# Products of zeros ahead of the recurrence's stages in the first six steps of a chunked delta-rule layer

## The edit

A small class issues products of an SBUF tile of zeros with itself (128 x 128 by 512 columns, bf16) into the bank that the stage has just opened. The real products of the stage follow with `start=True` on what they write. The counts are per stage: the first number for step 0, the second for steps 1 to 5, and none from step 6 on.

```diff
+class Turning:
+    def __init__(self, pe, still, counts, steps):
+        self.pe, self.still, self.counts, self.steps = pe, still, counts, steps
+
+    def __call__(self, stage, s, bank):
+        first, later = self.counts.get(stage, (0, 0))
+        for _ in range(first if s == 0 else later if s < self.steps else 0):
+            self.pe.matmul(bank[:], self.still[:, 0:P], self.still[:], start=True, stop=True)
...
+        "still": ctx.enter_context(nc.sbuf_tensor("still", [P, BANK], BF16)),
...
+            pool.memset(k["still"][:], 0.0)
             pool.memset(k["ident"][:], 0.0)
...
+CD_TURNING = {"turn_x": (0, 0), "turn_qk": (16, 1), "gram": (0, 0), "kS": (1, 1), "solve0": (1, 1), "carry1": (1, 1), "solve1": (1, 1), "carry2": (1, 1), "solve2": (1, 1), "carry3": (1, 1), "solve3": (1, 1), "o": (1, 1), "dS": (1, 1)}
+CD_TURNING_STEPS = 6
...
+            turning = Turning(pe, k["still"], CD_TURNING, CD_TURNING_STEPS)
...
                 dst = open_bank(s, "qkT")
+                turning("turn_qk", s, dst)
                 pe.wait_ge(N["kn_ready"], seq(s))
...
                 dst = open_bank(s, "kS", "qkT")
+                turning("kS", s, dst)
...
                     dst = open_bank(s, f"solve{b}", f"carry{b}" if b else "kS")
+                    turning(f"solve{b}", s, dst)
...
                     dst = open_bank(s, f"carry{b}", f"solve{b - 1}")
+                    turning(f"carry{b}", s, dst)
...
                 dst = open_bank(s, "o", f"solve{BLOCKS - 1}")
+                turning("o", s, dst)
...
                 dst = open_bank(s, "dS")
+                turning("dS", s, dst)
```

More of the change, by code:

```diff
@@ L2204, in turn_x @@
                 dst = open_bank(s, "xT")
+                turning("turn_x", s, dst)
                 for lane in range(LANES):
@@ L2226, in gram @@
                 dst = [open_bank(s, "G0", "qkT"), open_bank(s, "G1")]
+                turning("gram", s, dst[0])
                 for r in range(PAIRS):
```

## The computation

```python
def step(S, xs):
    qi, ki, ui, wi = xs
    attn = jnp.where(tri_lo, qi @ jnp.swapaxes(ki, -1, -2), 0.0)
    u_i = ui - wi @ S
    o = qi @ S + attn @ u_i
    return (S + jnp.swapaxes(ki, -1, -2) @ u_i, o)
```

## The kernel as it stood

| | value |
|---|---|
| time, median of 3 runs | 973.1 us (966.48 to 975.96) |
| the profiled execution's own time | 974.67 us |
| its span on the slowest core, core 3 | 972.7 us |
| spans of cores 0 to 7 | 957.4, 946.9, 971.2, 972.7, 951.7, 949.6, 952.0, 954.6 us |
| mean granted TensorE clock of cores 0 to 7 | 0.846, 0.853, 0.833, 0.821, 0.861, 0.862, 0.856, 0.858 |
| busy share of the span on core 3 | TensorE 83%, VectorE 60%, ScalarE 40%, GpSimd 28% |
| first instruction of the last phase on core 3 | 576.27 us |
| first matmul of the last phase on core 3 | 582.34 us |
| TensorE's idle time before that matmul | 38.87 us |

### One profiled run, no edit

The page is one execution under the profiler, slowest core; times in us unless marked ns, Lnnn a source line. Parts: engine busy times, 40 slices in busy tenths (PEclk is TensorE's granted clock), DMA queues, the critical chain, the costliest instruction groups (busy, mean ns, idle before and its releaser), DMA issues. The chain is left out here.

```text
span 972.7 us, 16777 instructions; the slowest of 8 cores (946.9 to 972.7 us)
## 1 busy us (share of the span) xinstructions
PE 802.8 (83%) x6088; PEld 664.6 (68%) x6088; DVE 581.9 (60%) x1801; ACT 390.9 (40%) x863; POOL 274.9 (28%) x490
## 2 busy tenths in 40 slices
PE   3697999999999988455988308989899999998876
PEld 2576887878787867345877306777677787776765
DVE  0477488676767575543336753658877687776420
ACT  1242353626262624334553101153455446536541
POOL 2022231212121212102752010215444353454430
PEclk9799999888888889667565655566789999998998
DMA  6100001010101010028986787620303113000000
GB/s 171 57 1 1 23 12 44 12 44 12 44 11 33 12 34 11 33 75 192 178 156 107 115 132 195 183 55 2 82 3 81 50 44 84 12 1 23 11 22 11
DMA packets 127585, 57.71 MB, mean 59 GB/s; under 512 B 88784, under 2 KB 126480, under 8 KB 127248
## 3 DMA queue, kind: packets, MB, share of 16 engines
q1 hardware_dynamic: 127504, 56.63, 25.3%
HBM read 38.69 MB, written 17.92 MB: 58 GB/s over the span
## 5 line engine op out<-in xcount | busy, mean ns | idle before, releaser
L409 POOL TENSOR_TENSOR a_shift<-a_mean_var,a_eps 128x2 f32<-128x2 f32 x32 | 6.5, 204 | 310.9 <-DVE a_mean_var L673 310.9
L690 DVE SCALAR_TENSOR_TENSOR a_cv<-a_raw,a_taps,a_cv 128x256 f32<-128x256 f32 x144 | 68.1, 546 | 8.2 <-ACT a_cv L556 7.3
L1781 POOL TENSOR_TENSOR c_stats<-c_l2sq,half 128x16 f32<-128x16 f32 x16 | 46.7, 2921 | 74.4 <-DVE c_l2sq L2055 74.4
L2347 PE MATMUL c_bank<-c_moe_xT,c_moe_w 128*128 128x256 f32 x256 | 63.4, 400 | 1.1 <-ACT c_moe_xT L1937 1.1
L770 PE MATMUL a_bank<-a_w,a_hidden 128*128 128x256 f32 x256 | 61.9, 404 | 1.6 <-ACT a_hidden L538 1.6
L883 PE MATMUL a_bank<-a_turned,a_w 128*128 128x256 f32 x256 | 61.4, 402 | 1.3 <-ACT a_turned L494 1.3
L2364 PE MATMUL c_bank<-c_moe_w,c_moe_hidden 128*128 128x256 f32 x256 | 59.8, 385 | 0.0
L770 PEld LDWEIGHTS a_bank<-a_w,a_hidden 128*128 128x128 f32 x256 | 51.0, 202 | 12.1 <-ACT a_hidden L538 4.7
L883 PEld LDWEIGHTS a_bank<-a_turned,a_w 128*128 128x128 f32 x256 | 51.1, 202 | 9.3 <-ACT a_turned L494 1.8
L1862 ACT ACTIVATE c_u<-c_bank 32x256 f32<-32x256 f32 x64 | 24.0, 375 | 82.0 <-PE c_bank L2254 81.3
L2347 PEld LDWEIGHTS c_bank<-c_moe_xT,c_moe_w 128*128 128x128 f32 x256 | 49.6, 200 | 9.1 <-ACT c_moe_xT L1937 1.3
(11 more groups left out here) (303 smaller groups left out, 1990.0 us busy)
## 6 DMA issues: line engine op xcount, KB each, us to landing
c_moe_w<-in_moe_w SPq DMA_DIRECT2D x2, 2048.0 KB, 14.6
a_x<-in_x SPq DMA_DIRECT2D x8, 256.0 KB, 4.2
a_w<-in_w SPq DMA_DIRECT2D x2, 1024.0 KB, 9.8
scratch_xb<-a_xb SPq DMA_DIRECT2D x8, 256.0 KB, 2.4
scratch_q<-a_qkv_rows SPq DMA_DIRECT2D x8, 256.0 KB, 2.8
scratch_k<-a_qkv_rows SPq DMA_DIRECT2D x8, 256.0 KB, 3.2
scratch_v<-a_qkv_rows SPq DMA_DIRECT2D x8, 256.0 KB, 3.2
i_qk<-scratch_q SPq DMA_DIRECT2D x16, 128.0 KB, 4.4
```

The lines of the kernel that those rows point to most:

```text
L690: ins = dve.scalar_tensor_tensor(cv[s][:, n, c], raw[s][:, n, c, j:j + TOK], taps[:, n, c, j:j + 1], cv[s][:, n, c], ALU.mult, ALU.add)
L1781: pool.tensor_tensor(stats[s % SLOTS][:, :, 0, :, 3], l2sq[s % SLOTS][:].rearrange("p (s h) -> p h s", s=SRC), k["half"][:].rearrange("p ( ...
L2347: ins = pe.matmul(dst[:, n * TOK:(n + 1) * TOK], moe_w1[:, ch, m * P:(m + 1) * P], moe_xT[:, ch], start=(ch == 0), stop=(ch == C - 1))
```

## Expected

The prediction took TensorE at half clock to bound the last phase's first steps; net gains of about 2 us in three steps and perhaps 3 in three make 15, taken as 11: 962 us, 945 to 984 in 8 of 10 cases.

## Measured

New time over old: 1.0099, so slower.

With the products of zeros the kernel took 977.75 us (median of 10 runs, 973.3 to 1002.38), the kernel before 967.92 us (10 runs, 963.23 to 975.96). The ratio is 1.0099, with a 95% interval of 1.006 to 1.0138: the change made the kernel slower by about 1%, although TensorE's clock rose.

The account below looks back on a forecast made before the run.

Parts of the forecast that it names:

- TensorE is the bound there, at half clock: First steps of the last phase: TensorE bounds, busy 5.00 of 5 us at clock 0.50; one step lasts 13.2 us.
- The sixteen products at the start are nearly free: Step 0, ahead of the first transposes: sixteen products, some 5 to 7 us, run while first keys are awaited.
- A step whose clock rises saves 5 of its 13 us of TensorE work and pays 2.8 us: Steps 0 to 5: 5 us saved less 2.8 us for eleven products, net about 2 us, in later three perhaps 3.
- The clock stays up for most of the stretch: First six steps of the last phase: 15 us gained if the clock stays up throughout, 11 us taken for occasional falls.
- The strongest way to the other side: In the stages: clock stays 0.50, 65 products add 29 us, about 1002 us; chance of slower by over 1% 0.24.

## Afterwards

### Why the prediction was wrong

The forecast was 962 us against a measured 973.1 us before, 11 us faster; measured were 977.75 against 967.92 us, about 10 us slower. The main cause of the slowdown: in the eight steps from the first keys-by-state product on, the zero products took 23.6 us of TensorE's time and TensorE waited 4.4 us longer, while the higher clock shortened the real products by only 18.7 us. That is 9.3 us more, on the six cores whose records are complete, and everything after these steps is unchanged at 137.7 us. With the sixteen products at the start alone, the same eight steps took 128.3 us, as in the kernel before (128.2 us); with the products in the stages alone they took 141.3 us.

- *TensorE is the bound there, at half clock.* Right for the first steps of the kernel before: core 3 was busy 118.0 of 129.0 us at a clock of 0.63. The step of 13.2 us that the forecast took for one at half clock ran at 0.63; steps wholly at 0.50 took 14.9 us. TensorE was also taken to stay the bound once faster, and in the later steps it did not. The kernel before shows this by itself: from step 5 to step 6 its core 6 took 17.1 us at a clock of 0.65, with TensorE busy for 16.6 us, and its core 7 took 17.0 us at 0.90, with TensorE busy for 13.0 us.
- *The sixteen products at the start are nearly free.* Right: they run while the first keys are awaited, and from the phase's first GpSimd instruction to the first keys-by-state product it took 8.6 us instead of 9.5 us.
- *A step whose clock rises saves 5 of its 13 us of TensorE work and pays 2.8 us, a net 2 us in each of the first three steps and 3 us in each of the next three.* **This is the step that failed, together with the next.** The saving came to 18.7 us, 3.1 us for each of the six steps with products. The price was 23.6 us, 3.9 us a step, 0.37 us a product instead of 0.25, and longer waits, which the sum put at nothing, came to 0.7 us a step. At a clock of 1.00 the price was near the forecast, 3.1 us for eleven products: a product of 512 columns costs 0.32 us when a product on 32 columns of the array follows it, 0.22 us ahead of a full-width one. At half clock it is 0.53 and 0.40 us. In steps 4 to 6 the gain was missing even at full clock: the intervals at 1.00 were 16.2, 16.8 and 16.9 us, together 1.6 us less than the kernel before took on the average (51.5 us), where the forecast had 9 us.
- *The clock stays up for most of the stretch.* It rose from 0.65 to 0.77 only, and it fell back to 0.50 on every core, at places where TensorE then carried zero products at half clock: one step took 20.9 us on core 1 against 13.0 us on core 2. In steps 1 to 3, where the forecast had a gain of 6 us, the average went from 46.4 to 51.9 us, while the fastest interval of any core for each of them adds up to 39.2 us, at clocks of 0.92 to 1.00. So where the clock held, the intervals show about the gain of the forecast (7.2 us, an estimate, since no core had the three in a row), and where it fell they reached 17.1, 21.0 and 24.4 us. Over all eight steps the fastest intervals add up to 118.3 us, which as an estimate of the best case is 9.9 us under the average of the kernel before and not 15. What makes one core fall and another not stays open. With two products in each stage the clock was 0.89 and the stretch 133.8 us, 3.5 us less than with one, but still 5.6 us over the kernel before: the clock was nearly held, and the time of the products took the gain. Whether one product a stage would pay if the clock held throughout is not shown; no run had that.
- *The strongest way to the other side: one product a stage does not hold the clock, 1002 us.* It had the direction and half the mechanism. The clock did rise, and gave 18.7 us back; 24 us of product time were near the 29 us that it named.

The same products in steps 8 to 13, where the clock was 1.00 without them, cost 12 us in the stretch from step 8 to step 15: 0.19 us for each of the 64 that lie in it. So they have a price even where the clock never falls. Issued ahead of the stage's wait for data instead of behind it, they left the first eight steps at 134.7 us, 2.6 us less than with the change, within the scatter of the cores, and 6.5 us more than before; their place is at most the lesser part of the loss. That the statistics on VectorE are what keeps a fast TensorE from gaining is read from the timeline; it was not tried by moving them.

### What to carry to other kernels

A stretch at half clock, with TensorE busy, is worth what the next engine's chain leaves of it once TensorE is fast: compare the same step on cores that already ran it at different clocks (here 14.9 us at 0.50 and 13.2 us at 0.63 from step 2 to 3, but 17.1 us at 0.65 and 17.0 us at 0.90 from step 5 to 6) before counting TensorE's own saving. Price the filler by start to start at the very places where it goes, and weigh it against that; here eleven products a step cost 3.9 us and gave back 3.1 us. Filler in a gap that exists anyway can be free (sixteen products in the wait for the first keys), filler between stages of a chain is not, and where it does not hold the clock part of it is paid at the half-clock price.

### What the runs showed of the hardware

- Two cores with the same instructions, the same clock of 1.00 and the same idle gap before the same product, 1.63 and 1.64 us, parted: one fell to 0.50, the other did not, and they were 7.8 us apart one step later. Core 2 fell after the next such gap. Under "TensorE: Matmul & The Clock Gate", section "A second HAM failure mode: psum-queue depth-cycling", the Trainium skill describes a kernel in which short idle times between groups of matmuls make the clock swing between its two levels. This trace agrees in that the clock of these two cores swings between 1.00 and 0.50 while TensorE has idle gaps of 1.64 us and shorter; that the gaps are what makes it fall is not shown here.
- A TensorE that is busy by the profile can stay at half clock: in the kernel before, core 3 was busy 19.54 of 20 us from 620 to 640 us, at 0.50. One wide product more in each stage raised the mean of the stretch from 0.65 to 0.77, two raised it to 0.89, one of 128 columns to 0.67.
- A product over the whole array costs more when a product on 32 columns of the array follows: 0.32 against 0.22 us at full clock, 0.53 against 0.40 us at half, for the same 512 columns. "TensorEngine Tiling (Array Packing)", section "Key Properties", in the Trainium skill says that changing the tiling mode drains TensorE. The traces agree in that such a change costs an extra 0.10 us at full clock and 0.13 us at half; that the drain is what takes them no run here separates.
